# Gathering rows four slots ahead instead of six, with the first slots' turning re-ordered, in a mixture-of-experts stage

## The chip, the cores and the metric

The kernel runs on one core of one Trainium2 chip. The metric is the time of one execution on the device, in microseconds (us). The engines are TensorE (PE, and PEld for its weight loads), VectorE (DVE), ScalarE (ACT), GpSimd (POOL) and SyncE (SP, which here only issues transfers and waits).

## The reference

The tensor x has 16 sequences of 256 tokens with 512 values each. The reference computes a quantised feed-forward block behind an adaptive normalisation, adds it to x, then a short convolution over each sequence whose result goes through a mixture of 8 experts:

```python
x = x + _L0_ffn_ref(_L0_cond_ref(x, ...), w1, w2, w3)
z = _L1_cond_ref(x, cond[:, None, :])          # convolution with 16 taps per sequence
logits = einsum('bsd,de->bse', z, Wr)
w, sel = top_k(logits, 2);  w = softmax(w)
for e in range(8):
    out = out + gate[..., e:e+1] * (einsum('bsd,df->bsf', z, We[e]) + be[e])
x = x + out
```

Each token thus goes to two of the eight experts, and both results, scaled by their gates, are added to its row of x.

## The kernel before

The first two thirds compute the feed-forward block and the convolution. The convolved tokens z are stored to a scratch tensor in device memory (`z_scratch`, 4096 rows and one for padding, 514 words each: 512 values and the token's two gates). The change touches only the last stage.

**Slots.** The tokens of each expert are cut into slots of 128 rows; `MT` = 71 slots hold all tokens twice, with padding. A table made on the chip gives for each slot its expert, the rows to gather (`IDG`) and the rows of the output to add to (`IDS`). Experts come one after the other. Slots are counted here from 0, as in the code.

**What one slot needs.** (1) POOL gathers its 128 rows from `z_scratch` by an indirect DMA into one of `UZ` = 7 buffers `ZR` (line 971). (2) PE turns the rows, four transposes into a PSUM bank, 4 or 5 by turns (`turn_r`, line 2168). (3) ACT copies the bank as the high part `ZH` (`z_high`, line 1311). (4) DVE subtracts that from the bank, which gives the low part `ZL` (`z_low`, line 1811), and computes the gate (line 1814). (5) PE multiplies: 12 matmuls of 128 x 512 into the PSUM bank m mod 4, with the expert's weights that are also split in a high and a low part (line 2186). (6) DVE adds the expert's bias on the way to one of `UN` = 4 buffers `YS` (line 1829). (7) ACT scales it by the gate (line 1322). (8) POOL adds the rows to the output by an indirect, accumulating DMA, the scatter (line 980).

**Orders written out by hand.** Every engine runs its own program in order and waits on semaphores. PE's slot m turns the rows of slot m + 1 and then multiplies those of slot m. ACT's slot m copies the high part of slot m + 1 first and then scales slot m; DVE likewise makes the low part of slot m + 1 first. One slot is an exception: `LATE` = 3. The rows of slot 3 are turned behind the products of slot 2, and their high and low parts are made behind slot 2's result on ACT and DVE.

**POOL's queue.** Gathers run six slots ahead: gathers 0 to 5, then for each slot m gather m + 6 and scatter m. Gathers 0 to 2 need only a part of `z_scratch`, gather 3 waits until all of it is stored. From slot 7 on a gather also waits for its buffer, that is until slot m - 7 has made its gate.

**When a scatter may go.** Two scatters that add to the same row must not be under way together. SP waits, for each slot, until the scatters that could share a row with it have landed, and then raises `rows_free` (line 716 holds the release). Slots 4 to 7 all wait for scatters 0 to 3; later slots for earlier ones by table.

**Weights.** SP reads an expert's weights (1 MB in four pieces and the bias) at slots 5 to 8, 13 to 16 and so on to 45 to 48, one piece per slot, and those of the second expert in slot 1. ACT copies their high part once per expert (line 1273), DVE subtracts for the low part in two pieces (line 1648).

Behind slot 0's products PE also turns a small table (line 2191) that SP and DVE read.

Of the kernel before, what the change touches and what calls it, by code (L numbers as in the profile page):

```python
# [32 lines left out]
def adaln_ffn_moe(nc, x, cond, taps, rms_w, WkT, WoT, gamma, beta, w1T, w2T, w3T, Wr, We, be, out):  # L33
# [31 lines left out]
    MT = NK + E - 1  # L65
    UN = 4
    UZ = 7
    ZW = D + 2
    ZP = D + 8
    LATE = 3  # L70
# [9 lines left out]
    with ctx:  # L80
# [659 lines left out]
        def _(pool):  # L740
# [222 lines left out]
            def gather(m):  # L963

                if m >= UZ:
                    pool.wait_ge(gate_done, m - UZ + 1)
                if m < LATE:
                    pool.wait_ge(z_free, m + 1)
                if m == LATE:
                    pool.wait_ge(z_out[1], 49)  # L970
                pool.indirect_dma_start(ZR[m % UZ][:, 0:ZW].bitcast(I32), None, z_d, bass.IndirectOffsetOnAxis(IDG[:, m:m + 1].bitcast(U32), 0)) \  # L971
                    .then_inc(zr_in[m % UZ], 16)

            def scatter(m):

                if m == 0:
                    pool.wait_ge(slots_done, 5)
                pool.wait_ge(ys_done, m + 1)
                pool.wait_ge(rows_free, m + 1)
                pool.indirect_dma_start(x1_d, bass.IndirectOffsetOnAxis(IDS[:, m:m + 1].bitcast(U32), 0), YS[m % UN][:], None,  # L980
                                        bounds_check=TOK - 1, oob_is_err=False, compute_op=ALU.add).then_inc(y_out[m % UN], 16)

            for m in range(UZ - 1):
                gather(m)
            for m in range(MT):
                if m + UZ - 1 < MT:
                    gather(m + UZ - 1)
                scatter(m)


# [1 line left out]
        def _(act):  # L992
# [277 lines left out]
            def high(e):  # L1270

                act.wait_ge(w_in[1][e % (E // 2)], 16 + 16 * (KD + 1) * (1 + 2 * e // E))
                nc.scalar.copy(W2[:, where[e], 0], WRAW[e][:]).then_inc(wh_done, 1)
# [32 lines left out]
            def z_high(m, i):  # L1306
                t = i % 2
                act.wait_ge(trz_done, m + 1)
                if m >= 2:
                    act.wait_ge(exp_done, m - 1)  # L1310
                nc.scalar.copy(ZH[t][:].rearrange("p k m -> p (k m)"), bank[4 + t]).then_inc(zh_done, 1)  # L1311
# [1 line left out]
            z_high(0, 0)  # L1313

            def slot(m, i, _):
                if m + 1 < MT and m + 1 != LATE:
                    z_high(m + 1, (i + 1) % UN)
                if (m + 4) % E == 0 and m + 4 < E * E:
                    high((m + 4) // E)
                act.wait_ge(bank_read, m + 1)  # L1320
                act.wait_ge(gate_done, m + 1)
                nc.scalar.activation(YS[i][:], YS[i][:], ACT.Copy, scale=SG2[i][:]).then_inc(ys_done, 1)  # L1322
                if m + 1 == LATE:
                    z_high(m + 1, (i + 1) % UN)

            over_slots(slot)


        @block.vector
        def _(dve):  # L1330
# [314 lines left out]
            def low(e, first, end):  # L1645

                dve.wait_ge(wh_done, e + 1)
                i = nc.vector.tensor_tensor(W2[:, where[e], 1, first:end], WRAW[e][:, first:end], W2[:, where[e], 0, first:end].bitcast(F32),  # L1648
                                            ALU.subtract)
                if end == KD:  # L1650
                    i.then_inc(w_low, 1)
# [154 lines left out]
            def z_low(m, i):  # L1806
                t, zr = i % 2, ZR[m % UZ]
                dve.wait_ge(zh_done, m + 1)
                if m >= 2:
                    dve.wait_ge(exp_done, m - 1)  # L1810
                nc.vector.tensor_tensor(ZL[t][:].rearrange("p k m -> p (k m)"), bank[4 + t],  # L1811
                                        ZH[t][:].rearrange("p k m -> p (k m)").bitcast(F32), ALU.subtract).then_inc(zl_done, 1)

                nc.vector.tensor_scalar(SG2[i][:], KSL[:, m:m + 1], zr[:, D + 1:D + 2], zr[:, D:D + 1],
                                        ALU.mult, ALU.add).then_inc(gate_done, 1)
# [1 line left out]
            z_low(0, 0)  # L1817

            def slot(m, i, e):
                if m + 1 < MT and m + 1 != LATE:  # L1820
                    z_low(m + 1, (i + 1) % UN)
                if (m + 3) % E < 2 and 0 < (m + 3) // E < E:
                    low((m + 3) // E, KD // 2 * ((m + 3) % E), KD // 2 * ((m + 3) % E + 1))
                dve.wait_ge(exp_done, m + 1)
                if m >= UN:
                    dve.wait_ge(y_out[i], 16 * (m // UN))
                if UN <= m < 2 * UN - 1:
                    nc.vector.sem_inc(landed, 1)
                nc.vector.tensor_tensor(YS[i][:], bank[i], BEB[:, bass.ds(e, 1), :].rearrange("p o d -> p (o d)"),  # L1829
                                        ALU.add).then_inc(bank_read, 1)  # L1830
                if m == 0:
                    dve.wait_ge(turned, 1)
                    nc.vector.tensor_copy(BEF4[:], bank[6][0:1, UN * MT:UN * MT + UN])
                    nc.vector.tensor_copy(BEF[:].rearrange("o m j -> o j m"), bank[6][0:1, 0:UN * MT].rearrange("o (j m) -> o j m", j=UN)) \
                        .then_inc(first_done, 1)
                if m + 1 == LATE:
                    z_low(m + 1, (i + 1) % UN)

            over_slots(slot, lambda m, n: registers(TEXP[0:1, m:n], mybir.EngineType.DVE, 0, E - 1))


        @block.tensor
        def _(pe):
# [10 lines left out]
            def block_sums(acc, sel, c, slot, last):  # L1854

                o = SELZ - NQ * c
                for g in range(NQ):
                    i = nc.tensor.matmul(acc[QD * g:QD * g + QD, :], sel[:, o:o + QD], X[:, slot(g), :], start=(c == 0), stop=(c == last))
                return i
# [8 lines left out]
            for c in range(TB):  # L1868
                pe.wait_ge(x_in[c], 16)
                i = block_sums(bank[5], SELW, c, lambda g: NT - KEEP + TB * g + c, TB - 1)  # L1870
# [3 lines left out]
            for k in range(KD):  # L1874
                i = nc.tensor.transpose(bank[7][:, P * k:P * k + P], R[:, P * k:P * k + P], IDF[:])
# [4 lines left out]
            for k in range(KD):  # L1880
                i = nc.tensor.matmul(bank[5], RT[:, k, :], WkS[:, k, :], start=(k == 0), stop=(k == KD - 1))
# [6 lines left out]
            for k in range(KD // 2, KD):  # L1888
                i = nc.tensor.matmul(bank[4], RT[:, k, :], WoS[:, k, :], start=False, stop=(k == KD - 1))
# [274 lines left out]
            def turn_r(m, i):  # L2164
                t = i % 2
                pe.wait_ge(zr_in[m % UZ], 16 * (m // UZ + 1))
                for k in range(KD):
                    x = nc.tensor.transpose(bank[4 + t][:, P * k:P * k + P], ZR[m % UZ][:, P * k:P * k + P], IDF[:])  # L2168
                x.then_inc(trz_done, 1)
# [4 lines left out]
            def slot(m, i, q):  # L2174
                if m == 0:
                    pe.wait_ge(first_done, 1)
                if m + 1 < MT and m + 1 != LATE:
                    turn_r(m + 1, (i + 1) % UN)
                pe.wait_ge(zl_done, m + 1)
                if m % E == 0 and m < E * E:  # L2180
                    pe.wait_ge(w_low, m // E + 1)
                if m < UN:
                    pe.wait_ge(z_done, 2 * NG - UN + 1 + m)
                for k in range(KD):
                    for n, (zz, part) in enumerate(((ZH, 0), (ZH, 1), (ZL, 0))):
                        x = nc.tensor.matmul(bank[i], zz[i % 2][:, k, :], W2[:, bass.ds(q, 1), part, k, :].rearrange("p o d -> p (o d)"),  # L2186
                                             start=(k == 0 and n == 0), stop=(k == KD - 1 and n == 2))
                x.then_inc(exp_done, 1)
                if m == 0:
                    for j in range(UN + 1):  # L2190
                        x = nc.tensor.matmul(bank[6][0:1, MT * j:MT * j + MT], BEFF[:, j:j + 1], IDF[:, 0:MT], start=True, stop=True)
                    x.then_inc(turned, 1)
                if m + 1 == LATE:
                    turn_r(m + 1, (i + 1) % UN)

            over_slots(slot, lambda m, n: registers(TPLC[0:1, m:n], mybir.EngineType.PE, 0, 10))


# [33 lines left out]
```

## Time and profile before

| what | value |
|---|---|
| median of 3 runs | 787.55 us (786.84 to 788.85) |
| the profiled execution, its own time | 787.93 us |
| its span, first to last instruction | 786.2 us |
| PE busy | 732.0 us, 93% of the span |
| POOL busy | 495.7 us, 63% |
| DVE busy | 524.7 us, 67% |
| ACT busy | 457.1 us, 58% |

The span is what the profile shows; the profiled execution took 1.73 us more than its span. Times in views count from the start of the span. The last stage, with the slots, runs from about 530 us to the end.

### The profile page before, as it was taken

Reading aid. Unit: us, or ns where it says so; the run is one execution under the profiler, and the core shown is the slowest. Engines: PE = TensorE matmul, PEld = TensorE weight load, DVE = VectorE, ACT = ScalarE, POOL = GpSimd, SP = SyncE. Lnnn points to the kernel's source line nnn. Section 1 sums busy time; section 2 is a strip of 40 time slices with the busy share of each in tenths; the row PEclk is TensorE's granted clock in tenths of the full one; section 3 lists DMA queues with packets and bytes.
Section 4 is the critical chain, followed back from the end, with each engine's and each line's share of the span. In section 5 each row is a group of like instructions: output and inputs, shape, how many; then the busy total and the mean of one; then the engine's idle time right before and its main releaser. Section 6 shows DMA issues by size and latency. Waiting matters only on the chain.

```text
span 786.2 us, 13697 instructions
## 1 busy us (share of the span) xinstructions
PE 732.0 (93%) x3888; PEld 482.0 (61%) x3888; DVE 524.7 (67%) x787; ACT 457.1 (58%) x743; POOL 495.7 (63%) x761
## 2 busy tenths in 40 slices
PE   7288999999999999999999779997899999999994
PEld 3032455555555555655555469996687788778883
DVE  1799788888888888668876433695555555555452
ACT  2877878778778777477876411572443444344331
POOL 1385888777877877657762420004678888787883
PEclk9679999999999999899999987999999999999998
DMA  9997356778776667457767457587899989999983
GB/s 346 402 331 234 87 106 148 152 141 160 146 141 142 145 147 168 91 111 148 148 111 124 94 107 163 108 215 160 202 213 223 193 183 226 212 193 187 164 157 44
DMA packets 233259, 133.09 MB, mean 169 GB/s; under 512 B 181122, under 2 KB 197506, under 8 KB 232162
## 3 DMA queue, kind: packets, MB, share of 16 engines
q1 hardware_dynamic: 212658, 93.98, 49.8%
q0 software_dynamic: 15904, 35.48, 23.6%
q10 hardware_dynamic: 4624, 2.77, 1.7%
q8 instruction: 33, 0.54, 0.3%
q14 instruction: 40, 0.33, 0.1%
HBM read 75.49 MB, written 37.82 MB: 144 GB/s over the span
## 4 chain that ended last, share of the span: by engine, by line
PE 79%; DMA 5%; DVE 5%; SPq 3%; ACT 3%; issue 2%; POOL 2%; POOLq 0%; DVEq 0%; ACTq 0%
PE PS L2186 21%; PE PS L1972 14%; PE PS L1989 14%; PE PS L2002 13%; PE PS L2059 6%; PE PS L2026 3%; PE PS L2168 3%; SPq L564 2%; DMA stage<-in_w1T 2%; PE PS L2035 2%; PE PS L2017 2%; DMA X<-in_x 1%; DMA ZR<-z_scratch,IDG 1%; DVE W L1648 1%; ACT JUNKW L1002 1%
## 5 line engine op out<-in xcount | busy, mean ns | idle before, releaser
L2186 PE MATMUL PS<-W,ZH 128*128 x568 | 183.3, 404 | 3.8 <-DVE ZL L1811 3.7
L971 POOL DMA_INDIRECT ZR<-z_scratch,IDG x71 | 76.3, 1074 | 91.1 <-DVE IDG L1780 61.7
L1322 ACT ACTIVATE YS<-YS,SG 128x512 f32<-128x512 f32 x71 | 51.4, 724 | 141.3 <-DVE YS L1829 141.3
L980 POOL DMA_INDIRECT out_x<-YS,IDS x71 | 112.6, 1586 | 32.3 <-ACT YS L1322 13.9
L1989 PE MATMUL PS<-W,QyT 128*128 128x512 bf16 x512 | 123.6, 386 | 2.0 <-DVE W L1360 2.0
L1972 PE MATMUL PS<-W,QyT 128*128 128x512 bf16 x512 | 124.4, 387 | 1.0 <-ACT QyT L1071 0.5
L2186 PEld LDWEIGHTS PS<-W,ZH 128*128 128x128 f32 x568 | 102.6, 190 | 25.5 <-issue 7.3
L2002 PE MATMUL PS<-W,QT 128*128 128x512 bf16 x512 | 116.1, 380 | 0.0
L2186 PE MATMUL PS<-W,ZL 128*128 x284 | 112.2, 395 | 0.0
L1811 DVE TENSOR_TENSOR ZL<-PS,ZH 128x512 fp32r<-128x512 f32 x71 | 49.1, 692 | 87.0 <-ACT ZH L1311 87.0
L1099 ACT ACTIVATE SG<-PS,sm 128x1024 f32<-128x1024 f32 x64 | 71.3, 1114 | 60.1 <-PE PS L1972 59.5
L1482 DVE TENSOR_TENSOR H<-SG,PS 128x1024 f32<-128x1024 f32 x64 | 77.9, 1217 | 20.7 <-PE PS L1989 16.2
L1989 PEld LDWEIGHTS PS<-W,QyT 128*128 128x128 bf16 x512 | 50.5, 99 | 64.8 <-issue 7.6
L1972 PEld LDWEIGHTS PS<-W,QyT 128*128 128x128 bf16 x512 | 50.6, 100 | 59.0 <-issue 8.1
L2002 PEld LDWEIGHTS PS<-W,QT 128*128 128x128 bf16 x512 | 50.2, 98 | 54.6 <-issue 1.3
L1105 ACT CAST Qh<-Ih 128x1024 bf16<-128x1024 int16 x64 | 66.7, 1043 | 25.0 <-DVE Ih L1496 24.6
L1488 DVE TENSOR_REDUCE sm<-H 128x1 f32<-128x1024 f32 x64 | 78.0, 1218 | 1.8
L2059 PE MATMUL PS<-BD,XW 128*128 128x128 f32 x512 | 64.2, 288 | 7.1 <-DMA BD<-taps_scratch 7.0
L1113 ACT ACTIVATE SG<-H 128x1024 f32<-128x1024 f32 x64 | 67.8, 1060 | 0.0
L2059 PEld LDWEIGHTS PS<-BD,XW 128*128 128x128 f32 x512 | 62.5, 204 | 8.1 <-DMA BD<-taps_scratch 6.8
L1829 DVE TENSOR_TENSOR YS<-PS,BEB 128x512 f32<-128x512 f32 x71 | 48.9, 689 | 27.5 <-PE PS L2186 27.5
L2186 PEld LDWEIGHTS PS<-W,ZL 128*128 128x128 f32 x284 | 53.7, 189 | 11.8
(285 smaller groups left out, 1135.0 us busy)
## 6 DMA issues: line engine op xcount, KB each, us to landing
X<-in_x SPq DMA_DIRECT2D x8, 1024.0 KB, 7.3
out_x<-X SPq DMA_DIRECT2D x32, 256.0 KB, 2.5
WRAW<-in_We SPq DMA_DIRECT2D x32, 256.0 KB, 5.7
ST<-out_x SPq DMA_DIRECT2D x28, 256.0 KB, 3.9
XR<-in_x SPq DMA_DIRECT2D x24, 256.0 KB, 4.4
stage<-in_w1T SPq DMA_DIRECT2D x4, 1024.0 KB, 14.9
stage<-in_w2T SPq DMA_DIRECT2D x4, 1024.0 KB, 11.9
stage<-in_w3T SPq DMA_DIRECT2D x4, 1024.0 KB, 18.2
```

What stands on the lines that cost most here:

```text
L971: pool.indirect_dma_start(ZR[m % UZ][:, 0:ZW].bitcast(I32), None, z_d, bass.IndirectOffsetOnAxis(IDG[:, m:m + 1].bitcast(U32), 0)) \
L980: pool.indirect_dma_start(x1_d, bass.IndirectOffsetOnAxis(IDS[:, m:m + 1].bitcast(U32), 0), YS[m % UN][:], None, bounds_check=TOK - 1, oob ...
L1099: nc.scalar.activation(SG[c][:], GP.rearrange("p a c -> p (a c)"), ACT.Silu, scale=OG[n % 2]).then_inc(silu_done, 1)
L1105: nc.scalar.copy(Qh[:, half], Ih[:, half]).then_inc(qh_done, 1)
L1113: nc.scalar.activation(SG[c][:], H[n % 2][:, half], ACT.Square, scale=FF ** -0.5, accum_out=(HSB if c else HSA)[n % 2]).then_inc(hsq_done, 1)
L1482: nc.vector.tensor_tensor(H[n % 2][:, half], SG[c][:], UP[c].rearrange("p a c -> p (a c)"), ALU.mult) \
L1488: nc.vector.tensor_reduce(HMC[n % 2][:, c:c + 1], H[n % 2][:, half], AX.X, ALU.max, apply_absolute_value=True).then_inc(hmc_done, 1)
L1972: i = nc.tensor.matmul(GP[:, a, :], QyT[t][:, k, :], W12[:, k, o:o + CH], start=(k == 0), stop=(k == KD - 1))
L1989: i = nc.tensor.matmul(UP[c][:, a, :], QyT[t][:, k, :], W12[:, k, o:o + CH], start=(k == 0), stop=(k == KD - 1))
L2002: i = nc.tensor.matmul(DN, QT[t][:, k, :], W3[:, k, :], start=(k == 0), stop=(k == KF - 1))
L2059: x = nc.tensor.matmul(bank[r % 4][:, P * i:P * i + P], rows, BD[:, GI * g + i, :, 1 - part, :], start=(part == 0), stop=(part == 1))
L2186: x = nc.tensor.matmul(bank[i], zz[i % 2][:, k, :], W2[:, bass.ds(q, 1), part, k, :].rearrange("p o d -> p (o d)"), start=(k == 0 and n == ...
```

## The change

Gathers run four slots ahead: gathers 0 to 3 first, then for each slot m gather m + 4 and scatter m. There are still seven buffers. On PE the rows of slot 2 are, like those of slot 3, turned behind the products of the slot in front. On ACT and DVE the exception is gone: the high and low parts of slot 3 are made ahead of slot 2's result, as for every other slot.

```diff
 # POOL
-            for m in range(UZ - 1):
+            for m in range(UN):
                 gather(m)
             for m in range(MT):
-                if m + UZ - 1 < MT:
-                    gather(m + UZ - 1)
+                if m + UN < MT:
+                    gather(m + UN)
                 scatter(m)
...
 # ACT
             def slot(m, i, _):
-                if m + 1 < MT and m + 1 != LATE:
+                if m + 1 < MT:
                     z_high(m + 1, (i + 1) % UN)
...
                 nc.scalar.activation(YS[i][:], YS[i][:], ACT.Copy, scale=SG2[i][:]).then_inc(ys_done, 1)
-                if m + 1 == LATE:
-                    z_high(m + 1, (i + 1) % UN)
...
 # DVE
             def slot(m, i, e):
-                if m + 1 < MT and m + 1 != LATE:
+                if m + 1 < MT:
                     z_low(m + 1, (i + 1) % UN)
...
-                if m + 1 == LATE:
-                    z_low(m + 1, (i + 1) % UN)
...
 # PE
-                if m + 1 < MT and m + 1 != LATE:
+                if m + 1 < MT and m + 1 not in (2, LATE):
                     turn_r(m + 1, (i + 1) % UN)
...
-                if m + 1 == LATE:
+                if m + 1 in (2, LATE):
                     turn_r(m + 1, (i + 1) % UN)
```

## Rows read from the trace of the kernel before

**Rows 1.** The chain that ended last, share of the span by engine.

```profile
PE 79%; DMA 5%; DVE 5%; SPq 3%; ACT 3%; issue 2%; POOL 2%; POOLq 0%; DVEq 0%; ACTq 0%
```

**Rows 2.** Busy time by stretches: PE, PEld, DVE, ACT, POOL, clock, DMA, GB/s.

```profile
600.00:650.00 50.00, 49.16 (x243) 40.07 (x242) 27.74 (x50) 21.55 (x32) 40.58 (x31) 1.00 0.93 202
```

**Rows 3.** Timeline of POOL: start, duration, instruction, idle time before it.

```profile
543.97 0.94 POOL L971 DMA_INDIRECT ZR<-z_scratch,IDG  x1 [8.39 <-ACT YS L1322]
...
548.97 1.63 POOL L980 DMA_INDIRECT out_x<-YS,IDS  x1 [0.30 <-ACT YS L1322]
...
558.56 1.59 POOL L980 DMA_INDIRECT out_x<-YS,IDS  x1 [0.30 <-issue]
...
564.73 1.59 POOL L980 DMA_INDIRECT out_x<-YS,IDS  x1 [3.29 <-SPq L716]
566.62 1.55 POOL L971 DMA_INDIRECT ZR<-z_scratch,IDG  x1 [0.30 <-issue]
```

**Rows 4.** Timeline of PE and VectorE where the first slots run.

```profile
537.80 0.91 PE L2186 MATMUL PS<-W,ZH 128*128 x2
...
542.31 0.78 PE L2191 MATMUL PS<-IDF,BEFF 128*1 128x71 f32 x10
543.93 0.66 PE L2168 MATMUL PS<-IDF,ZR 128*128 128x128 f32 x4 [0.85 <-DMA ZR<-z_scratch,IDG]
544.35 0.71 PE L2186 MATMUL PS<-W,ZH 128*128 x2
...
545.25 0.69 DVE L1811 TENSOR_TENSOR ZL<-PS,ZH 128x512 fp32r<-128x512 f32 x1 [1.39 <-ACT ZH L1311]
...
553.00 0.72 PE L2186 MATMUL PS<-W,ZH 128*128 x2 [0.79 <-DVE ZL L1811]
```

**Rows 5.** Gathers, line 971: all; begun at 566.62; 592 to 604; 606 to 616.

```profile
L971 POOL DMA_INDIRECT ZR<-z_scratch,IDG x71: 942/987/2557, 530.2 to 760.9; - x71
...
DMA to landing us min/median/max: 3.4/5.2/9.3
...
DMA to landing us min/median/max: 6.5/6.5/6.5
...
DMA to landing us min/median/max: 5.4/6.0/6.2
...
DMA to landing us min/median/max: 4.1/4.3/4.5
```

**Rows 6.** Timelines of ACT, POOL and PE around slots 8, 14, 18 and 68.

```profile
594.40 0.72 ACT L1322 ACTIVATE YS<-YS,SG 128x512 f32<-128x512 f32 x1 [2.67 <-DVE YS L1829]
...
606.76 0.72 ACT L1322 ACTIVATE YS<-YS,SG 128x512 f32<-128x512 f32 x1 [2.02 <-DVE YS L1829]
...
770.86 0.73 ACT L1322 ACTIVATE YS<-YS,SG 128x512 f32<-128x512 f32 x1 [1.99 <-DVE YS L1829]
...
592.96 1.66 POOL L971 DMA_INDIRECT ZR<-z_scratch,IDG  x1 [0.30 <-DVE SG L1814]
...
598.11 1.59 POOL L980 DMA_INDIRECT out_x<-YS,IDS  x1 [0.30 <-issue]
...
772.36 1.55 POOL L980 DMA_INDIRECT out_x<-YS,IDS  x1 [1.64 <-ACT YS L1322]
...
569.00 0.60 PE L2168 MATMUL PS<-IDF,ZR 128*128 128x128 f32 x4
...
602.51 0.60 PE L2168 MATMUL PS<-IDF,ZR 128*128 128x128 f32 x4
...
615.29 0.60 PE L2168 MATMUL PS<-IDF,ZR 128*128 128x128 f32 x4
```

**Rows 7.** Busy time by stretches around slot 0; the granted clock is third from last.

```profile
536.00:538.00 2.00, 0.59 (x5) 0.62 (x6) 1.55 (x6) 0.06 (x1) 0.00 (x0) 1.00 1.05 312
...
540.00:541.00 1.00, 1.00 (x3) 0.77 (x3) 0.00 (x0) 0.00 (x0) 0.00 (x0) 0.50 1.27 183
```

**Rows 8.** Waits of PE in the slots from 553 to 776: total, times, longest.

```profile
PE PS L2186 <- DVE ZL L1811: 3.7, 8, 0.8
```

## Prediction

> **What bounds the kernel now.** I read the chain that ended last first. TensorE (PE) carries 79% of it, so a wait that ends at a matmul is a wait that counts [rows 1]. The change sits in the last stage, 71 slots of 128 rows. The table by stretches shows there a PE that is busy 49.2 of 50 us and a GpSimd (POOL) that is busy 40.6 of 50 [rows 2]. POOL's figure leaves out the 0.30 us that stand before nearly each of its DMA instructions. In the timeline of POOL one slot costs a scatter of 1.59, a gather of 0.99 (median of all) and twice 0.30: 3.18 us [rows 5, 6]. PE's slot costs 3.19 us (the turning of slot 23's rows starts at 615.29, that of slot 19's at 602.51: four slots in 12.78) [rows 6]. So two engines run at the same pace, and POOL is late: the result of slot 14 is scaled by 594.40 + 0.72 = 595.12. Where POOL has nothing before it, it starts a scatter 0.77 us after that copy's end (slot 68: 770.86 + 0.73 to 772.36), so slot 14 could go at 595.90, and goes at 598.11, 2.2 late [rows 6]. That lateness costs nothing today, because gathers run six slots ahead: the rows of slot 19 are asked for at 592.96, land 6.2 later at 599.2 (the longest of its four) and are turned at 602.51, 3.3 us to spare [rows 5, 6].
>
> The same two views show how the stage starts. Gather 3 has to wait until 543.97 for the stored tensor; gathers 4, 5 and 6 stand ahead of scatter 0, which goes at 548.97 [rows 3]. PE waits for the rows of slot 2 until 543.93 and starts the products of slot 1 only at 544.35 [rows 4].
>
> **The change, part by part.**
>
> *Slot 2's rows behind the products of slot 1.* PE is free after the small products of line 2191, 542.31 + 0.78 = 543.09 [rows 4], so slot 1 starts 1.25 us sooner. Its products take 2.8, to 545.9. Then the turning of slot 2 stands bare: from its start to the end of the low part it takes 545.25 + 0.69 - 543.93 = 2.0 us [rows 4], and some 0.1 until the matmul. Slot 2 starts at 548.0; before, it began one slot (2.8) after 544.35, at 547.2. The gain has become a loss of 0.8.
>
> *Slot 3's copies ahead of slot 2's results (ACT, VectorE).* Products of slot 2 end at 550.8, turning to low part 2.0, so slot 3 starts at 552.9. Before: 553.00, as ACT and VectorE did slot 2's result first [rows 4]. Together -0.1 us; bounds -1.25 (all of the head start) and +0.8. The result of slot 2 now waits behind slot 3's copies: low part at 552.8, VectorE's sum and ACT's scaling some 0.7 each, 0.8 to POOL, so scatter 2 goes at 555.1 and gather 7 behind it at 557.0. With the median landing of 5.2 [rows 5] that is 562.2; slots go on at 3.19 from 552.9, and slot 7's rows are due at 562.1. I take 0; bounds 0 and 4.2 (the longest landing, 9.3). Scatter 3 waits for slot 3's products, which have not moved, and stays at about 558.5.
>
> *Gathers four ahead.* No instruction is added or dropped. In the POOL queue gather m+4 now stands right behind scatter m-1, where gather m+6 stood. Each gather goes two slots later, each early scatter two gathers sooner; whatever holds a scatter now holds the rows four slots on.
>
> First place: scatter 4. SyncE releases it only when scatters 0 to 3 have landed. It went at 564.73, 6.2 us after scatter 3 at 558.56, with POOL idle for 3.29 of it [rows 3]. Scatter 3 doesn't move, so scatter 4 doesn't. Behind it stood gather 11, at 566.62; now gather 9 stands there. Gather 11 landed in 6.5 us [rows 5], so gather 9 lands at 573.1. Its rows were turned at 569.00 [rows 6], and would now be due at 568.9: PE stands still for 4.2 us. Bounds: 1.1 with the shortest landing of all (3.4), 7.0 with the longest (9.3); I take 6.5, as it is the landing of a gather issued at that very place.
>
> The clock. PE had been busy 0.59 of the 2 us before 538; the products of slot 0 ran then at a granted clock of 0.50, the 1.2 GHz level, and took 542.31 - 537.80 = 4.5 us instead of 2.8 [rows 4, 7]. A stall of 4.2 with no work in it is nearest to that: +1.7, bounds 0 and 1.7.
>
> Second place: each expert's weights. After the stall POOL is no longer late, and scatter m goes 0.77 after its copy, gather m+5 1.59 + 0.30 behind. For slot 14 that is 595.12 + 0.77 + 1.89 = 597.8, and landing 6.2 (the gathers begun from 592 to 604 land in 5.4 to 6.2, while an expert's weights are read) gives 604.0 against a turning at 602.51: 1.5 late. For slot 18: 606.76 + 0.72 + 0.77 + 1.89 = 610.1, with 4.3 (gathers from 606 to 616, no load) 614.4 against 615.29: 0.9 early [rows 5, 6]. So PE waits once for every expert's load and not between. Loads run at slots 5 to 8 and then five times more, to slot 48. PE already waits 3.7 us in 8 pieces for low parts in these stretches [rows 8]; a stall right ahead covers part of that, so I take 1.2 and not 1.5: 5 x 1.2 = 6.0. Bounds: 0 (all landings as in the quiet stretch) and 5 x 2.2 = 11.0, where each load has also a gather of 1.66 like that of 592.96 instead of 0.99 [rows 6]: 0.67 more on 1.5.
>
> After the last load I take 0, as in the quiet stretch. At the end POOL has no gathers left and scatters go as results come, before as after: the end moves with PE.
>
> **Sum.** -0.1 + 4.2 + 1.7 + 6.0 = +11.8 us, on the profiled execution's own 787.93 (span 786.2): 799.7. That execution lies 0.38 above the median of 787.55, so 799.3 for the median.
>
> **Rivals.**
>
> *One shift and no more.* The stall takes POOL's lateness out once, and four slots of PE, 12.78, then hold the loop copy, scatter, gather, landing, products also under load, as the load thins with the pace. For it: slot 14 misses by only 1.5. Against: the landings of 6 are there in each load. -0.1 + 4.2 + 1.7: 793.4; without the clock 791.7.
>
> *Short landings.* With fewer transfers under way, gathers land in 3.4 to 4.3 us also at scatter 4. The stall is 1.1 to 2.0, nothing recurs: 788.6 to 789.5. For it: the minimum of 3.4 is that sort of case. Against: the median of all 71 is 5.2 [rows 5]. The Trainium skill (DMA: Bandwidth & Descriptors, section Anatomy of one DMA) gives a fixed 2.0 us plus bytes over 436e3 for a GpSimd DMA; for 128 rows of 514 words, 263,168 bytes, that is an estimate of 2.6 us, a stall of 0.3 and a time of 787.8. The trace disagrees: no gather of the 71 landed under 3.4.
>
> *Not slower.* Scatter 0 goes 2.5 us sooner (546.5), the writes queue less, and scatter 3 lands early enough that scatter 4 isn't held. The point: without the 3.0 of its wait beyond the usual 0.30, scatter 4 goes at 561.7, if scatter 3 has landed 3.1 after its start; gather 9 then goes at 563.6 and lands in time with 5.2. Then the start decides: 787.4, at best 786.3 with the whole head start. Against: scatter 4 came 6.2 us after scatter 3, and every load must land its gathers under 4.7.
>
> *Worse.* POOL's 3.18 leaves it no room to catch up against 3.19, so each hold stays in the queue: 4.2 + 1.7 + 11.0 - 0.1 = 16.8: 804.3.
>
> **How the numbers follow.** Forecast 0.47, one shift 0.25, worse 0.14, short landings 0.09, not slower 0.05. A measurement tells 0.3%, 2.4 us, from no change: below 785.2 is faster, above 789.9 slower. Short landings are mostly within that, part over; not slower is nearly all within it. Faster 0.03, same 0.08, slower 0.89. The range goes from 791, just under the single shift, to 806, over the worse case.
>
> **What would show it.** In the trace after: products of slot 1 at 543.1, of slot 3 near 552.9; scatter 0 at 546.5; scatter 4 near 564.7 and gather 9 at 566.6; a PE wait for the gathered rows of slot 9 of about 4 us, followed by products at half clock; then one or two such waits in each of five loads, and none after the last; scatters that wait for ACT, not for POOL's own queue. In the table of waits, the turning's wait for ZR goes from a few us to some 15. The forecast is wrong if scatter 4 goes well before 564, if gathers land in 4 us, or if the late waits are missing.

## The result, and the profile after

The changed kernel takes 804.3 us (median of four runs, 800.24 to 804.74), the kernel before in the same comparison 787.84 (786.84 to 788.85): a ratio of 1.0197 [1.0162, 1.0233]. It is slower by 2%, inside the range of 791 to 806 and 5.0 above the forecast of 799.3. The profiled execution took 804.36 with a span of 802.6, 16.4 over the span before. Gather 0 was issued at 531.02 in it and at 530.23 before, so 0.8 of the 16.4 came before the first gather.

The chain that ended last, kernel after, share of the span by engine:

```profile
PE 64%; DMA 14%; issue 8%; SPq 4%; POOL 3%; DVE 3%; ACT 3%; POOLq 0%; DVEq 0%; ACTq 0%
```

Against [rows 1], TensorE has lost 15 points of the chain and transfers have gained 9. Which transfers, the table of PE's waits from 540 to the end shows (line waited at, what it waited for: us in total, times, longest):

```profile
PE PS L2164 <- DMA ZR<-z_scratch,IDG: 16.7, 13, 4.1
PE PS L2182 <- DVE ZL L1809: 1.9, 2, 1.5
```

PE waits for gathered rows 13 times, 16.7 us; in the kernel before this was 1.9 in 2. The small waits for low parts of [rows 8], 3.7 us, have nearly gone; they are the cover that the prediction counted on.

Next the timelines of POOL and ACT, kernel after. Each row is start, duration, instruction, and in brackets the idle time before it and what ended it:

```profile
544.96 0.94 POOL L971 DMA_INDIRECT ZR<-z_scratch,IDG  x1 [8.59 <-DMA z_scratch<-ZS]
546.21 0.94 POOL L971 DMA_INDIRECT ZR<-z_scratch,IDG  x1 [0.30 <-issue]
547.46 1.63 POOL L980 DMA_INDIRECT out_x<-YS,IDS  x1 [0.30 <-issue]
...
559.40 1.59 POOL L980 DMA_INDIRECT out_x<-YS,IDS  x1 [0.76 <-ACT YS L1322]
...
565.51 1.59 POOL L980 DMA_INDIRECT out_x<-YS,IDS  x1 [3.23 <-SPq L716]
567.40 0.99 POOL L971 DMA_INDIRECT ZR<-z_scratch,IDG  x1 [0.30 <-issue]
...
601.65 0.72 ACT L1322 ACTIVATE YS<-YS,SG 128x512 f32<-128x512 f32 x1 [2.75 <-DVE YS L1827]
...
603.20 1.59 POOL L980 DMA_INDIRECT out_x<-YS,IDS  x1 [1.06 <-ACT YS L1322]
605.09 0.99 POOL L971 DMA_INDIRECT ZR<-z_scratch,IDG  x1 [0.31 <-issue]
...
743.44 1.59 POOL L980 DMA_INDIRECT out_x<-YS,IDS  x1 [2.23 <-issue]
```

Read it beside [rows 3]. Gather 3 is now at 544.96, one gather and scatter 0 (547.46) follow. Scatter 3 stands at 559.40, and scatter 4 is held by SyncE as before: 3.23 us of idle time, at 565.51. Behind it, at 567.40, now goes gather 9 and not gather 11. At slot 14 the scaled result is ready at 601.65 + 0.72 = 602.37 and its scatter goes 0.83 later; in [rows 6] that gap was 2.99. POOL is no longer late; it waits for ACT, and the gather behind the scatter waits with it.

The timeline of PE, kernel after, at the start, at slot 9, and at slots 19 and 23 (x4 is the turning of one slot's rows):

```profile
546.54 0.60 PE L2164 MATMUL PS<-IDF,ZR 128*128 128x128 f32 x4
548.63 0.72 PE L2182 MATMUL PS<-W,ZH 128*128 x2 [1.49 <-DVE ZL L1809]
551.49 0.60 PE L2164 MATMUL PS<-IDF,ZR 128*128 128x128 f32 x4
553.59 0.66 PE L2164 MATMUL PS<-IDF,ZR 128*128 128x128 f32 x4 [1.51 <-DMA ZR<-z_scratch,IDG]
554.00 0.71 PE L2182 MATMUL PS<-W,ZH 128*128 x2
557.72 0.66 PE L2164 MATMUL PS<-IDF,ZR 128*128 128x128 f32 x4 [0.74 <-DMA ZR<-z_scratch,IDG]
...
575.16 0.66 PE L2164 MATMUL PS<-IDF,ZR 128*128 128x128 f32 x4 [4.07 <-DMA ZR<-z_scratch,IDG]
575.57 0.71 PE L2182 MATMUL PS<-W,ZH 128*128 x2
579.99 0.60 PE L2164 MATMUL PS<-IDF,ZR 128*128 128x128 f32 x4
...
610.92 0.65 PE L2164 MATMUL PS<-IDF,ZR 128*128 128x128 f32 x4 [0.53 <-DMA ZR<-z_scratch,IDG]
...
625.30 0.65 PE L2164 MATMUL PS<-IDF,ZR 128*128 128x128 f32 x4 [1.40 <-DMA ZR<-z_scratch,IDG]
```

At 575.16 PE has stood still for 4.07 us for the rows of slot 9. The products behind it take 579.99 - 575.57 = 4.4 us where a slot needs 2.8. The windows of the kernel after (PE, PEld, DVE, ACT, POOL, granted clock, DMA, GB/s) show why:

```profile
571.00:575.00 4.00, 0.09 (x1) 0.00 (x0) 1.47 (x3) 0.80 (x2) 3.29 (x3) 1.00 0.82 203
576.00:579.00 3.00, 3.00 (x9) 2.31 (x8) 0.87 (x2) 0.43 (x1) 2.21 (x2) 0.53 1.09 288
600.00:650.00 50.00, 47.57 (x237) 38.26 (x236) 25.70 (x46) 20.70 (x31) 36.96 (x30) 1.00 0.92 194
```

PE did 0.09 us of work in the four before 575, and from 576 to 579 the granted clock is 0.53, close to the 1.2 GHz level. From 600 to 650, where [rows 2] had PE busy 49.16, it is busy 47.57 and POOL 36.96 instead of 40.58.

Last, from issue to landing in the kernel after: all gathers; gather 9 alone; those begun from 575 to 723:

```profile
DMA to landing us min/median/max: 3.4/4.8/9.5
...
DMA to landing us min/median/max: 7.7/7.7/7.7
...
DMA to landing us min/median/max: 3.4/5.4/6.9
```

Where the time went can be read off the starts of the turnings. These are slots 8, 12, 51 and 70, first in the kernel before, then in the kernel after:

```profile
565.42 0.60 PE L2168 MATMUL PS<-IDF,ZR 128*128 128x128 f32 x4
579.23 0.60 PE L2168 MATMUL PS<-IDF,ZR 128*128 128x128 f32 x4
708.27 0.60 PE L2168 MATMUL PS<-IDF,ZR 128*128 128x128 f32 x4
769.82 0.60 PE L2168 MATMUL PS<-IDF,ZR 128*128 128x128 f32 x4
```

```profile
567.37 0.60 PE L2164 MATMUL PS<-IDF,ZR 128*128 128x128 f32 x4
586.41 0.60 PE L2164 MATMUL PS<-IDF,ZR 128*128 128x128 f32 x4
722.27 0.64 PE L2164 MATMUL PS<-IDF,ZR 128*128 128x128 f32 x4
786.25 0.60 PE L2164 MATMUL PS<-IDF,ZR 128*128 128x128 f32 x4
```

The differences are 1.95, 7.18, 14.00 and 16.43. Counted from gather 0 the first is 1.2; then 5.2 are lost between slots 8 and 12, 6.8 between 12 and 51 (the five loads of weights) and 2.4 after that. The same working, done for the profiled executions of most kernels below, splits their loss (us; positive is later than the kernel before in the same stretch). What comes before gather 0 is left out; gather 0 went at 528.84 to 531.09 us in these executions:

| kernel | gather 0 to slot 8 | 8 to 12 | 12 to 51 | 51 to 70 |
|---|---|---|---|---|
| after | 1.2 | 5.2 | 6.8 | 2.4 |
| e1, gathers four ahead, old order | -0.4 | 6.4 | 5.2 | 3.7 |
| e3, five ahead | -0.3 | 0.5 | 2.9 | 0.0 |
| e4, distance cut behind the hold | -0.3 | 6.0 | 5.0 | 3.8 |
| e6, after, weights not read | 0.0 | 5.8 | 2.6 | 2.8 |
| e8, after, no hold | 2.3 | -1.0 | 6.9 | 3.4 |
| e9, before, no hold | 1.5 | 0.0 | 0.0 | 0.0 |
| e10, after, no hold, weights not read | 1.0 | 0.0 | 5.2 | 4.2 |
| e11, turned within, six ahead | 0.0 | 0.0 | 0.0 | 0.0 |
| e12, five ahead, no hold | -0.3 | 0.2 | 0.1 | 0.0 |

### The profile page after: what moved, and what is told of

It is laid out like the page before. It is cut to its first block, busy times and chain, and to the rows that moved or that the text cites. A ratio compares the mean times of both kernels' runs of the same rounds, so it can differ in the third digit from the quotient of the medians.

```text
span 802.6 us, 13656 instructions
## 1 busy us (share of the span) xinstructions
PE 731.8 (91%) x3847; PEld 481.1 (60%) x3888; DVE 525.3 (65%) x787; ACT 457.6 (57%) x743; POOL 492.6 (61%) x761
## 4 chain that ended last, share of the span: by engine, by line
PE 64%; DMA 14%; issue 8%; SPq 4%; POOL 3%; DVE 3%; ACT 3%; POOLq 0%; DVEq 0%; ACTq 0%
PE PS L1968 13%; PE PS L1985 13%; PE PS L1998 13%; PE PS L2182 8%; DMA ZR<-z_scratch,IDG 7%; PE PS L2055 6%; DMA out_x<-YS,IDS 3%; PE PS L2022 3%; SPq L564 2%; DMA stage<-in_w1T 2%; PE PS L2031 2%; PE PS L2013 2%; PE PS L2164 2%; DMA X<-in_x 1%; POOL ZR L971 1%
## 5 line engine op out<-in xcount | busy, mean ns | idle before, releaser
L971 POOL DMA_INDIRECT ZR<-z_scratch,IDG x71 | 71.8, 1011 | 91.5 <-DVE IDG L1778 61.9
L1998 PE MATMUL PS<-W,QT 128*128 128x512 bf16 x498 | 113.9, 379 | 0.9 <-issue 0.2
L2164 PE MATMUL PS<-IDF,ZR 128*128 128x128 f32 x284 | 43.7, 276 | 20.1 <-DMA ZR<-z_scratch,IDG 19.9
```

What stands on the lines that cost most here:

```text
L1998: i = nc.tensor.matmul(DN, QT[t][:, k, :], W3[:, k, :], start=(k == 0), stop=(k == KF - 1))
```

## Experiments

The theory: the distance of four takes two slots, 2 x 3.19 = 6.4 us, from every gather's lead, and POOL's lateness, which the hold of scatter 4 makes, stops being free. The rivals: the new order of the first slots costs the time; the loss is tied to that one hold; the loads of weights make it.

**e1: the distance alone.** The kernel before with the gather loop of the change.

```diff
-            for m in range(UZ - 1):
+            for m in range(UN):
                 gather(m)
             for m in range(MT):
-                if m + UZ - 1 < MT:
-                    gather(m + UZ - 1)
+                if m + UN < MT:
+                    gather(m + UN)
```

> Only the gathers run four ahead; slots 2 and 3 are turned and copied in the order of before. Theory (the distance of the gathers carries the whole loss): 801 to 806, with the stall of about 4 us at slot 9. Rival (the re-ordered start carries a good part, as in the changed kernel slot 8's turning came some 1.2 us later than the stage's own shift explains, and the results of slots 1 and 2 wait behind copies): 797 or less.

Measured: 802.36, ratio 1.0186 [1.0166, 1.0206]. PE's waits from 540 on, kernel e1:

```profile
PE PS L2168 <- DMA ZR<-z_scratch,IDG: 15.6, 14, 4.1
```

Nearly as long in total as in the kernel after, with the same longest wait: the distance alone makes the loss.

**e2: the order alone.** The kernel after with the gather loop of before (the diff of e1 turned round).

> Only the order of slots 2 and 3 on PE, ACT and DVE is changed; gathers stay six ahead. Theory (distance): 787.0 to 788.6, no wait for gathered rows behind slot 4. Rival (the order): 791 or more.

Measured: 787.65, ratio 1.0007 [0.9992, 1.0022]. The order of slots 2 and 3 costs and gains nothing that can be told. The first rival is out.

**e3: five ahead.** The kernel after with `UN + 1` in the loop.

```diff
-            for m in range(UN):
+            for m in range(UN + 1):
...
-                if m + UN < MT:
-                    gather(m + UN)
+                if m + UN + 1 < MT:
+                    gather(m + UN + 1)
```

> The changed kernel with the gathers five ahead. Theory: behind scatter 4 stands gather 10; lands near 573.1 for a turning due at 572.9, so a stall of 0.3, and rows with 3.3 us to spare in a load lose one slot of 3.2: 788 to 790, POOL still late. A rival by which the order at the start does the harm: as much as the order alone gives. A rival by which every slot taken off the distance costs the same: half of the 16.5, 796.

Measured: 789.38, ratio 1.0027 [1.0012, 1.0041]. Waits of PE from 540 on, kernel e3:

```profile
PE PS L2164 <- DMA ZR<-z_scratch,IDG: 1.9, 4, 0.9
```

One slot of 3.2 us gives nearly all of it back. The loss doesn't grow in proportion to the distance taken away; all but 0.27% of it comes between five and four.

**e4: six ahead past the hold, then four.** Gathers run six ahead through scatter 4; none is issued ahead of scatters 5 and 6; then four ahead. If the loss sat at the hold, the stall of slot 9 would vanish.

```diff
-            for m in range(UN):
-                gather(m)
+            asked = 0
             for m in range(MT):
-                if m + UN < MT:
-                    gather(m + UN)
+                while asked < min(MT, m + (UZ if m < UN + 1 else UN + 1)):
+                    gather(asked)
+                    asked += 1
                 scatter(m)
```

> The changed kernel, but gathers run six ahead until scatter 4, then none is issued ahead of scatters 5 and 6, and from scatter 7 on they run four ahead. Theory (each load of weights makes gathers late again): no stall of 4 us at slot 9 and no half clock there, but the late waits in the loads and behind them stay: 796 to 800. Rival (one shift, the hold of scatter 4 is what costs): 792 or less.

Measured: 801.5, ratio 1.0194 [1.0164, 1.0223]: longer than the theory had it. Timelines of POOL, ACT, SyncE and PE, kernel e4:

```profile
562.98 1.59 POOL L980 DMA_INDIRECT out_x<-YS,IDS  x1 [2.94 <-SPq L716]
...
566.68 0.72 ACT L1322 ACTIVATE YS<-YS,SG 128x512 f32<-128x512 f32 x1 [2.67 <-DVE YS L1827]
...
569.79 0.60 SPq L441 DMA_DIRECT2D WRAW<-in_We  x1
570.36 1.55 POOL L980 DMA_INDIRECT out_x<-YS,IDS  x1 [2.88 <-ACT YS L1322]
572.22 1.02 POOL L971 DMA_INDIRECT ZR<-z_scratch,IDG  x1 [0.30 <-issue]
...
578.08 1.11 PE L2164 MATMUL PS<-IDF,ZR 128*128 128x128 f32 x4 [3.15 <-DMA ZR<-z_scratch,IDG]
```

The hold is still there (2.94 before 562.98), and slot 9 doesn't stall: up to slot 10 the kernel is level with before. But then gather 11 goes at 572.22, behind scatter 6, and PE waits 3.15 us for it, two slots after the place where it waited before; by slot 12 the loss is 6.0 in place of 5.2.

Scatter 6 is late, though POOL had been idle for 2.88 before it. The view names ACT as what ended that idle time, but slot 6's own result was scaled by 566.68 + 0.72 = 567.40, 2.96 sooner. SyncE came last: in slots 5 to 8 it reads a piece of weights right behind each release, and its piece of slot 6 goes at 569.79, the scatter 0.57 later. Slots 7 and 8 show the same (pieces at 572.99 and 576.09, scatters at 573.61 and 576.81). So the lag that the hold leaves sits in SyncE's releases too, which here come 3.1 to 3.2 us apart, and not only in POOL's queue. This is read from the times; no run takes it out by itself. The price, then, doesn't hang on that one spot: where the lead was shortened later, the lag was paid later.

**e5: three ahead.** The loop of e3 with `UN - 1`.

> The changed kernel with the gathers three ahead. Theory (a closed loop: products, 2.5 us to the scatter, 1.9 to the gather, the landing of 4.3 to 6.5, one slot of products 3.2, together 11.9 to 14.1 for three slots): 4.0 to 4.7 us per slot instead of 3.28, over some 66 slots 46 to 90 us more than before: 835 to 878. A rival by which only POOL's own pace of 3.18 limits the stage and the distance costs one shift per slot of it: 815 or less.

Measured: 870.29, ratio 1.1057 [1.1033, 1.1081]. Waits of PE from 540 on, kernel e5:

```profile
PE PS L2164 <- DMA ZR<-z_scratch,IDG: 57.9, 35, 3.4
```

Here the waits recur for the whole stage.

**e6: the kernel after without reading the weights of experts 2 to 7.**

```diff
-            queue.dma_start(WRAW[r][:, k, :], rows[k]).then_inc(signal, 16)
+            if r < 2:
+                queue.dma_start(WRAW[r][:, k, :], rows[k]).then_inc(signal, 16)
...
```

ACT and VectorE still make the planes of these experts, but out of a plane of expert 1, so the output is not the reference's. The biases are still read.

> The changed kernel without the reading of the weights of experts 2 to 7 (left out: their planes are filled with copies of expert 1's second plane; the copies on ACT and VectorE and the reading of the biases stay, the output is not the reference's). Theory (landings of 6 to 7 under the weights' transfers make gathers late in every load): gathers land near 4.4 from slot 11 on, the 6.9 us that come between slot 10 and slot 51 mostly go, 796 to 799. Rival (the copies on ACT and VectorE, which delay the results in the same slots, do it): 802 or more.

Measured: 799.54, ratio 1.0154 [1.0132, 1.0176], 4.8 less than the kernel after. Waits of PE from 568 to 725, first kernel after, then kernel e6:

```profile
PE PS L2164 <- DMA ZR<-z_scratch,IDG: 13.2, 9, 4.1
```

```profile
PE PS L2167 <- DMA ZR<-z_scratch,IDG: 8.1, 7, 3.9
```

The stall of about 4 stays; the rest falls from 9.1 to 4.2. In the table of losses the stretch of the five loads goes from 6.8 to 2.6: about 4.2 of it go with the weights' transfers.

**e7: the same edit in the kernel before.**

> The kernel before with the same reading left out. Theory: its gathers land with 2 to 8 us to spare, so the transfers cost it nothing: 786 to 788.5. If the weights' transfers slow the stage by themselves, as by a slower table of addresses or slower scatters: under 785.

Measured: 787.72, ratio 1.0006 [0.9992, 1.0019]. With six ahead the loads were free.

**e8: the kernel after without the hold.** In slots 4 to 7 SyncE waits only for the scatter four in front, whose buffer is taken over, and not for all those before.

```diff
-                if m >= UN:
+                if UN <= m < 2 * UN:
+                    sp.wait_ge(y_out[m - UN], 16)
+                if m >= 2 * UN:
```

> The changed kernel, but slots 4 to 7 no longer wait until scatters 0 to 3 have all landed; each waits for the scatter four in front. Theory (the hold makes the first stall of 4.1 us): scatter 4 goes some 1.9 sooner, right behind gather 8, gather 9 lands some 2 sooner, the stall is 2.2 and the clock may stay up: 800.5 to 802.5. Rival (the first stall is the distance itself, POOL's queue being behind by then): unchanged within 1 us, 803.3 to 805.

Measured: 796.89 (795.93, 796.23, 797.55, and one run of 804.87), ratio 1.0152 [1.0092, 1.0212]; the one long run, as long as the kernel after, makes the interval wide, and why it is long is not known. Timelines of POOL and PE, kernel e8:

```profile
560.09 1.59 POOL L982 DMA_INDIRECT out_x<-YS,IDS  x1 [0.45 <-issue]
562.00 0.66 PE L2166 MATMUL PS<-IDF,ZR 128*128 128x128 f32 x4 [1.29 <-DMA ZR<-z_scratch,IDG]
566.29 0.66 PE L2166 MATMUL PS<-IDF,ZR 128*128 128x128 f32 x4 [0.85 <-DMA ZR<-z_scratch,IDG]
```

Windows of kernel e8 behind these waits, columns as above:

```profile
567.00:572.00 5.00, 5.00 (x25) 4.14 (x24) 1.77 (x4) 1.82 (x4) 2.58 (x2) 1.00 0.96 231
572.00:577.00 5.00, 5.00 (x27) 4.16 (x27) 2.92 (x6) 1.26 (x3) 4.16 (x3) 1.00 0.79 161
```

Scatter 4 isn't held, no long stall comes, and the clock stays at 2.4 GHz. The 5.2 us between slots 8 and 12 are gone, and the two waits ahead of slot 8 (2.1) are all that comes in their place, which shows that the hold makes the stall and the half clock behind it. The stretch of the loads loses 6.9, as the kernel after does (6.8): the hold has no part in that.

**e9: the kernel before without the hold.**

> The kernel before (gathers six ahead, its own order of slots 2 and 3), but slots 4 to 7 wait only for the scatter four in front. Theory (POOL is 2.6 to 2.9 us late from slot 4 to slot 64 because the hold of 3.3 us stays in a queue that can't catch up, and nobody on PE waits for it): POOL's scatters go within 1 us of their results, time unchanged, 786 to 788.7. Rival (POOL is late by its own pace, hold or no hold): scatters are again 2 us and more late in the middle of the stage; the time is unchanged too, so the trace decides.

Measured: 788.33, ratio 0.9999 [0.9979, 1.002]. Timelines of ACT and POOL, kernel e9, slot 14:

```profile
594.66 0.72 ACT L1324 ACTIVATE YS<-YS,SG 128x512 f32<-128x512 f32 x1 [2.67 <-DVE YS L1831]
596.21 1.59 POOL L982 DMA_INDIRECT out_x<-YS,IDS  x1 [0.99 <-ACT YS L1324]
```

The scatter goes 0.83 behind the copy's end, where [rows 6] had 2.99. From slot 3 to slot 52 no scatter of e9 goes more than 1.3 behind its copy, so in these slots POOL's lateness came from the hold, and with six ahead it cost nothing. A second lag, not from the hold, begins at scatter 53: POOL is idle for 1.80 us before it, which the profile puts down to nothing ("issue"), and up to slot 64 the scatters then go some 2.1 behind their copies.

**e10: the kernel after without the hold and without the weights** (the edits of e8 and e6).

> The changed kernel without the hold of slots 4 to 7 and without the reading of the weights of experts 2 to 7 (left out as in the run that leaves only that out: planes filled with copies, output not the reference's). Theory (hold and transfers are two separate costs): the two savings of 7.4 and 4.8 add up, 791 to 793.5; what is left is the loop's late waits by the copies on ACT and VectorE, the biases and the stretch behind the last load. If one hides in the other: 795 or more.

Measured: 797.48 against 788.81 for the kernel before on that chip, ratio 1.0112 [1.0082, 1.0143]. The two savings do not add. Waits of PE from 540 on, kernel e10:

```profile
PE PS L2169 <- DMA ZR<-z_scratch,IDG: 10.7, 14, 1.5
```

Nothing is lost between slots 8 and 12, but the stretch of the loads still loses 5.2, where e6 loses 2.6, and the end 4.2. Many short waits are left. The four runs of e10 lie far apart (795.26, 795.83, 799.13 and 800.9), and the profiled one is 799.13, so its row in the table is that of one of the longer.

**e11: the aim of the reorder, another way.** Copies ordered as in the change, gathers six ahead, and the turning of slot 2 (and 3) put inside the products of the slot in front instead of behind them.

```diff
...
+                    if (m, k) in ((1, 0), (2, 1)):
+                        turn_r(m + 1, (i + 1) % UN)
...
-                if m + 1 in (2, LATE):
-                    turn_r(m + 1, (i + 1) % UN)
```

> Gathers six ahead as before, parts of slot 3 copied ahead of slot 2's result as in the change, but PE turns the rows of slot 2 within the products of slot 1 (behind a quarter of them) and those of slot 3 within the products of slot 2. Theory: the turning is hidden, slot 1 starts 1.25 us sooner and nothing is given back; slot 3 then waits for the rows of slot 4, which land near 551.5, and starts at 552 instead of 553: 1 us less than before, 786.2 to 787.2 at a median of 787.5 for before. Rival (the start has no effect on the end): the same as before within 0.1%.

Measured: 789.05, ratio 1.0007 [0.9993, 1.002]. Timeline of PE, kernel e11:

```profile
553.02 0.66 PE L2164 MATMUL PS<-IDF,ZR 128*128 128x128 f32 x4 [2.71 <-DMA ZR<-z_scratch,IDG]
```

Slot 3 is turned 2 us sooner than before, counted from gather 0, and PE then waits 2.71 for the rows of slot 4. In the start a sooner PE only meets the gathers sooner.

**e12: five ahead without the hold.** The edits of e3 and e8.

> Five ahead, and slots 4 to 7 wait only for the scatter four in front. Theory (five ahead lost its 0.27% because POOL was late by the hold's 3 us and one slot of distance is 3.2): POOL is late by under 1 us, gathers land with 1 us and more to spare, and the time is that of before within 0.1%. Rival (a gather that lands in 6 to 7 us under load is late five ahead too): 0.2 to 0.4% slower than before, as with the hold.

Measured: 786.78 against 786.94, ratio 0.9996 [0.9983, 1.0009]. Waits of PE from 540 on, kernel e12:

```profile
PE PS L2166 <- DMA ZR<-z_scratch,IDG: 0.4, 1, 0.4
```

The 0.27% that five ahead cost came from the hold.

## Why the prediction was right, and where it was off

The direction was right, and the mechanism in the stall, the clock and the one wait in each load; the sum was short: +16.4 us of span where it said +11.8. Term by term:

| step | predicted | measured |
|---|---|---|
| start, to slot 8 | -0.1 | +1.2 |
| stall at slot 9 | 4.2 | 4.1 waited, 4.2 later |
| half clock behind it | 1.7 | 1.6, of which 1.0 is left by slot 12 |
| five loads of weights | 6.0 | 6.8 |
| after the last load | 0 | 2.4 |
| before gather 0 | - | 0.8 |
| sum | 11.8 | 16.4 |

*The stall.* It came at the slot named and for the cause named: scatter 4 held by SyncE, gather 9 behind it. e8 takes the hold away and the stall goes with it. That 4.07 met 4.2 so closely is in part luck: gather 9 went 0.8 later than forecast with the whole stage, landed in 7.7 and not 6.5, and PE came to it 2.2 later (at 575.16 - 4.07 = 571.09 and not 568.9). And scatter 4 was the place, not the whole cause: e4 cut the distance elsewhere and paid there.

*The clock.* As forecast, a stall with almost no work in it (0.09 us) was followed by a granted clock of 0.53. The Trainium skill (TensorE: Matmul & The Clock Gate, section HAM oscillation — how this bites in real kernels) describes that a wait for a DMA can throttle TensorE again; the rows agree for this wait. In other kernels waits of 4.09 (e1), 3.86 (e6) and 3.15 us (e4) were followed by 0.50, while e11's of 2.71 and e8's of 1.29 and 0.85 left the clock at 1.00.

*The loads.* Scatters go right behind ACT's copies, and PE waits once in each load, as forecast: 1.22, 1.40, 1.66, 1.65 and 1.35 us for the rows of slots 15, 23, 31, 39 and 47. "Not between" did not quite hold: slots 19, 26 and 42 wait for 0.53, 0.47 and 0.84. And the weights' transfers, the cause that the step named, make only part of it: e6 reads no weights and the stretch still loses 2.6, e10 5.2, so of the 6.8 only 4.2 go with the weights. In e6 the gathers of those same five slots still land in 5.3 to 6.3 us, against a median of 4.3; each goes 0.3 to 1.5 us ahead of the read of an expert's biases, which e6 keeps, as it keeps the copies of weights on ACT and VectorE. That either of these makes the rest was not tested. It also stays open why taking the weights away saves 4.2 with the hold in place and only 1.7 without it (6.9 to 5.2).

*After the last load.* The step "I take 0, as in the quiet stretch" failed: the stretch is not quiet. The last expert's weights are read by slot 48, but their parts are still made on ACT and VectorE in slots 52 to 54. The last of it, from the timeline of VectorE, kernel after:

```profile
738.80 1.22 DVE L1646 TENSOR_TENSOR W<-WRAW,W 128x1024 fp32r<-128x1024 f32 x1
```

The result of slot 54 is scaled by 741.38, 3.87 behind that of slot 53 where a slot takes 3.19. And scatter 54 goes at 743.44, 2.06 behind its copy in place of 0.83: POOL is idle for 2.23 before it, which the profile puts down to nothing. The same idle time of 2.2 stands before scatter 54 in e1, e4, e6, e8 and e10; its cause is open. The gather behind it went at 745.33, and PE waited 0.87 us at 749.80 and 0.41 later on. Those are 1.3 of the 2.4; for the rest no wait is recorded, and the clock granted from 749 to 764 is 1.00. Every kernel with gathers four ahead loses 2.4 to 4.2 here, every one with five or six nothing.

*The start.* "Together -0.1" was +1.2 in the profiled execution. Gathers 4 and 5 landed in 7.3 and 8.3 us, and PE waited 1.51 and 0.74 for them; the step had asked only after the rows of slot 7, with a landing of 5.2. With the same order of the first slots and four ahead, e6 lost 0.0, so this term may differ from one execution to the next. e2 shows only that the order with six ahead is nothing on the median.

*The rivals.* One shift and no more falls: 9.2 us are lost behind slot 12. Short landings fall: the median of all gathers is 4.8, and 7.7 where it mattered. The Trainium skill's fit (DMA: Bandwidth & Descriptors, Anatomy of one DMA), an estimate of 2.6 us, is again under the shortest landing, 3.4. Not slower falls, as scatter 4 was held for 3.23. Worse gave 804.3, the measured time to the digit, but by a mechanism that isn't there: the hold does not stay in the queue (0.83 us from copy to scatter at slot 14), and the loads cost 6.8 and not 11.0. That the number was met, by the start and the end, which that rival had at nothing, is luck.

## What to carry to other kernels

A prefetch distance has to cover the whole loop that frees the next request: here the result's copy, the scatter, the gather behind it and its landing. Work out how long a landing may take before anyone waits: at slot 19 the result in front was ready at 602.37, its gather went at 605.09, and PE would have been free at 610.92 - 0.53 = 610.39, so a landing up to 5.3 us costs nothing; measured landings have a median of 5.4 in that stretch and reach 6.9. One slot more, 3.2, makes it 8.5 and covers them all; one less makes it 2.1 and covers none, as the shortest is 3.4: five ahead cost 0.27% (0 without the hold), four 2.0%, three 10.6%. And look for the time by which the issuing queue lags behind: a queue that needs 3.18 of every 3.19 us makes up hardly any of a hold (in the kernel before, scatter 4 goes 3.80 us behind its copy and scatter 64 still 3.36), and the lag, which a long lead hides, falls due where the lead is cut.

## What was not expected of the hardware

Landings of one and the same kind of gather ran from 3.4 to 9.5 us. Without the weights' transfers, those begun from 575 to 715 have a median of 4.3 (e6) where the kernel after has 5.4 (575 to 723); so here the weights beside the gathers are worth 1 us of a landing, nearly as much as the term of 1.2 for one load. A wait of 4.07 us cost a further 1.6 in clock, while e8's waits of 1.29 and 0.85 us left the clock up.
